# Moving one multiply of the FFN's block quantiser from VectorE to GpSimd

**Trace summary.** One profiled execution on the slowest core, in us unless ns is written; L12 is line 12 of the kernel. 1 busy time (PEld: TensorE's weight loads), 2 busy tenths in 40 slices (PEclk: granted clock), 3 DMA queues, 4 the chain that ended last, 5 costly groups with the idle time before them and its releaser, 6 DMA issues.

```text
span 1241.4 us, 35485 instructions
## 1 busy us (share of the span) xinstructions
PE 1129.1 (91%) x14019; PEld 704.4 (57%) x14019; DVE 1107.8 (89%) x2074; ACT 1008.7 (81%) x1319; POOL 792.9 (64%) x911
## 2 busy tenths in 40 slices
PE   1579787699999999999999999999999999998766
PEld 0356332166666666666666666666666666667645
DVE  6787667599999999999999999999999999874787
ACT  3344666599999999999999999999999999776733
POOL 4651772057776777667776777677767776893541
PEclk9888999699999999999999999999999999999978
DMA  4000977624050505314050523325051422000000
GB/s 122 1 1 23 347 290 227 173 38 105 9 113 3 112 5 110 82 33 99 15 113 2 113 54 60 75 40 112 2 112 28 87 50 40 3 2 2 2 9 26
DMA packets 68709, 88.11 MB, mean 71 GB/s; under 512 B 42112, under 2 KB 51264, under 8 KB 68544
## 3 DMA queue, kind: packets, MB, share of 16 engines
q1 hardware_dynamic: 68544, 85.84, 28.2%
HBM read 58.36 MB, written 27.33 MB: 69 GB/s over the span
## 4 chain that ended last, share of the span: by engine, by line
PE 78%; DVE 9%; ACT 4%; POOL 4%; DMA 2%; issue 2%; SPq 1%; ACTq 0%; POOLq 0%; DVEq 0%
PE ps L1339 27%; PE ps L1360 20%; PE ps L1290 11%; PE ps L1364 9%; PE ps L1182 3%; POOL arena L517 2%; PE ps L1157 1%; DMA q_lo<-arena 1%; DVE arena L1041 1%; DVE arena L837 1%; PE ps L1426 1%; PE ps L1312 1%; ACT arena L605 1%; DVE arena L871 1%; DVE arena L1002 1%
## 5 line engine op out<-in xcount | busy, mean ns | idle before, releaser
L721 ACT ACTIVATE arena<-ps,shift 128x1024 f32<-128x1024 f32 x512 | 568.9, 1115 | 42.2 <-PE ps L1339 35.2
L1026 DVE TENSOR_TENSOR arena<-arena 128x768 f16<-128x768 f32 (+1 forms) x512 | 583.1, 1141 | 13.3 <-ACT arena L721 13.3
L517 POOL TENSOR_TENSOR arena<-arena 128x256 f16<-128x256 f32 (+1 forms) x512 | 337.5, 660 | 285.9 <-ACT arena L721 285.9
L1360 PEld LDWEIGHTS ps<-arena 128*128 128x128 bf16 x4096 | 358.9, 97 | 113.6 <-issue 78.8
L1339 PE MATMUL ps<-arena 64*128 64x512 f16 x3328 | 404.8, 378 | 0.4 <-DMA arena<-mrow 0.4
L1360 PE MATMUL ps<-arena 128*128 128x129 f16 x4096 | 397.6, 222 | 4.1 <-POOL arena L517 3.3
L1364 PE MATMUL ps<-arena 128*128 128x65 f16 x4096 | 387.7, 193 | 0.3 <-issue 0.3
L1002 DVE CUSTOM_DVE_ANT_0 arena<-ps,arena 128x512 f32<-128x512 f32 x512 | 349.6, 683 | 34.0 <-PE ps L1298 27.1
L1364 PEld LDWEIGHTS ps<-arena 128*128 128x128 f16 x4096 | 362.7, 98 | 0.5 <-issue 0.5
L702 ACT ACTIVATE arena<-ps 128x512 f32<-128x512 f32 x512 | 304.2, 594 | 40.9 <-PE ps L1290 26.8
L1339 PEld LDWEIGHTS ps<-arena 64*128 64x128 f16 x3328 | 161.5, 95 | 168.4 <-issue 3.8
(11 more groups left out here) (139 smaller groups left out, 1036.4 us busy)
## 6 DMA issues: line engine op xcount, KB each, us to landing
arena<-q_hi SPq DMA_DIRECT2D x64, 256.0 KB, 5.2
v_all<-arena SPq DMA_DIRECT2D x16, 516.0 KB, 2.7
arena<-v_all SPq DMA_DIRECT2D x16, 516.0 KB, 10.1
arena<-dk_hi SPq DMA_DIRECT2D x32, 256.0 KB, 4.1
arena<-q_lo SPq DMA_DIRECT2D x32, 256.0 KB, 6.1
arena<-dk_lo SPq DMA_DIRECT2D x32, 256.0 KB, 6.7
q_hi<-arena SPq DMA_DIRECT2D x8, 512.0 KB, 4.2
dk_hi<-arena SPq DMA_DIRECT2D x8, 512.0 KB, 3.7
```

The source lines that it names most:

```text
L517: nc.gpsimd.tensor_tensor(pl[:, r, 0:n], pf[:, r, 0:n], pf[:, r, 0:n].bitcast(BF16)[:, 1::2], ALU.subtract).then_inc(split_p, 1)
L721: nc.scalar.activation(pf[:, s % RING, :].rearrange("p (b c) -> p b c", b=2), ps[:, 2 * (s % 2):2 * (s % 2) + 2, :], ACT.Exp, scale=DK ** ...
L1026: nc.vector.tensor_tensor(pl[:, r, n:2 * QW], pf[:, r, n:2 * QW], pf[:, r, n:2 * QW].bitcast(BF16)[:, 1::2], ALU.subtract).then_inc(split_ ...
L1360: nc.tensor.matmul(o, pf[:, r, cols].bitcast(BF16)[:, 1::2], vt, start=(k == 0 and i == 0 and q % 2 == 0), stop=False, skip_group_check=True)
```

**Starting point.**

| | value |
|---|---|
| median of 3 runs | 1238.81 us (1238.14 to 1241.41) |
| the profiled execution: its own time | 1243.19 us |
| the profiled execution: span of the trace | 1241.4 us |
| granted TensorE clock, mean | 0.968 of full speed |
| busy: PE, DVE, ACT, POOL | 1129.1, 1107.8, 1008.7, 792.9 us |
| the chain that ended last, shares: PE, DVE, ACT, POOL | 78%, 9%, 4%, 4% |
| the 16 codes multiplies on VectorE (L871), median of one | 892 ns |

**Computes.**

```python
def fp4_quant_dequant(x):                  # blocks of 16 along the last dim
    xb = x.reshape(shape[:-1] + (shape[-1] // BLOCK, BLOCK))
    scale = jnp.maximum(jnp.max(jnp.abs(xb), axis=-1, keepdims=True) / 6.0, 1e-12)
    xn = xb / scale
    idx = jnp.searchsorted(_MID, jnp.abs(xn))
    return (_GRID[idx] * jnp.sign(xn) * scale).reshape(shape)
def ffn(x, w_gate, w_up, w_down):          # D = 128, FF = 352
    h = silu(fp4_linear(x, w_gate)) * fp4_linear(x, w_up)
    return fp4_linear(h, w_down)
x = y                                      # (1, 2048, 128)
x = x + 0.5 * ffn(layernorm(x), ...)
x = x + attention(layernorm(x), ...)       # 16 heads of 64
x = x + 0.5 * ffn(layernorm(x), ...)
```

**Modification.** In groups 4 to 7 and 9 to 15 GpSimd does the multiply h * (1/scale). `hq` becomes two buffers. In these groups VectorE computes the scales of group g+1 ahead of the rounding of group g, where before they came after it; GpSimd does the multiply of g+1 ahead of `scale_h(g)`. `abs_h(g)` now waits for the rounding of g-1.

```diff
-        sil, hbuf, hq, hd = (A(2 * FF) for _ in range(4))
+        sil, hbuf, hd = (A(2 * FF) for _ in range(3))
+        hq = [A(2 * FF) for _ in range(2)]
...
+        def pool_codes(g):
+            return g % PAIRS >= 4 or g > PAIRS
+
+        def inverses(g):
+            return sum(pool_codes(a) for a in range(g + 1))
...
+            def codes_h(g):                                    # GpSimd
+                if not pool_codes(g):
+                    return
+                pool.wait_ge(h_inv, inverses(g))
+                blocks = lambda z: z.rearrange("p (b c) -> p b c", c=QB)
+                nc.gpsimd.tensor_tensor(blocks(hq[g % 2]), blocks(hbuf), hinv[g % 2].unsqueeze(2).broadcast_to([P, HB, QB]),
+                                        ALU.mult).then_inc(h_codes, 1)
...
             for i in range(PAIRS - 1):
+                codes_h(i + 1)
                 scale_h(i)
...
+                codes_h(PAIRS + i + 1)
                 scale_h(PAIRS + i)
...
             def abs_h(g):
                 act.wait_ge(h_codes, g + 1)
-                nc.scalar.activation(ps[:, 6:8, 0:FF], tiles(hq, 2), ACT.Abs, scale=2.0 ** 22).then_inc(h_abs, 1)
+                if g:
+                    act.wait_ge(h_neg, g)
+                nc.scalar.activation(ps[:, 6:8, 0:FF], tiles(hq[g % 2], 2), ACT.Abs, scale=2.0 ** 22).then_inc(h_abs, 1)
...
                 blocks = lambda z: z.rearrange("p (b c) -> p b c", c=QB)
-                block_scale(blocks(hbuf), ham[g % 2], hsc[g % 2], hinv[g % 2])
-                nc.vector.tensor_tensor(blocks(hq), blocks(hbuf), wide(hinv[g % 2], HB), ALU.mult
+                block_scale(blocks(hbuf), ham[g % 2], hsc[g % 2])
+                if pool_codes(g):
+                    nc.vector.reciprocal(hinv[g % 2], hsc[g % 2]).then_inc(h_inv, 1)
+                    return
+                link(nc.vector.reciprocal(hinv[g % 2], hsc[g % 2]))
+                nc.vector.tensor_tensor(blocks(hq[g % 2]), blocks(hbuf), wide(hinv[g % 2], HB), ALU.mult
                                         ).then_inc(h_codes, 1)
...
                 for i in range(PAIRS - 1):
                     gate(g0 + i + 1)
+                    if pool_codes(g0 + i + 1):
+                        codes_h(g0 + i + 1)
                     round_h(g0 + i)
                     if i:
                         residual(g0 + i - 1, i - 1)
-                    codes_h(g0 + i + 1)
+                    if not pool_codes(g0 + i + 1):
+                        codes_h(g0 + i + 1)
```

More of the change, by code:

```diff
@@ L213, in macaron_kernel @@
             sem("h_codes"), sem("h_abs"), sem("h_neg"), sem("h_taken"), sem("pad_h"))
-        gu_turned, hq_last = sem("gu_turned"), sem("hq_last")
+        gu_turned, hq_last, h_inv = sem("gu_turned"), sem("hq_last"), sem("h_inv")
         x_turned, xt_ready = sem("x_turned"), sem("xt_ready")
@@ L833, in wide, with block_scale @@
                 return a.unsqueeze(2).broadcast_to([P, nb, QB])
-            def block_scale(src, am, scale, inv):
+            def block_scale(src, am, scale, inv=None):
                 link(nc.vector.tensor_reduce(am, src, AX.X, ALU.max, apply_absolute_value=True))
                 link(nc.vector.tensor_scalar(scale, am, SIXTH, TINY, ALU.mult, ALU.max))
-                link(nc.vector.reciprocal(inv, scale))
+                if inv is not None:
+                    link(nc.vector.reciprocal(inv, scale))
             def codes_x(a, b):
@@ L876, in round_h @@
                 dve.wait_ge(h_abs, g + 1)
-                link(nc.vector.scalar_tensor_tensor(out=tiles(hq, 2), in0=ps[:, 6:8, 0:FF], scalar=MAGIC,
-                                                    in1=tiles(hq, 2), op0=ALU.max, op1=ALU.add))
+                link(nc.vector.scalar_tensor_tensor(out=tiles(hq[g % 2], 2), in0=ps[:, 6:8, 0:FF], scalar=MAGIC,
+                                                    in1=tiles(hq[g % 2], 2), op0=ALU.max, op1=ALU.add))
                 if g:
@@ L882, in round_h @@
                 nc.vector.scalar_tensor_tensor(out=tiles(hd, 2), in0=ps[:, 6:8, 0:FF], scalar=MAGIC,
-                                               in1=tiles(hq, 2), op0=ALU.max, op1=ALU.subtract).then_inc(h_neg, 1)
+                                               in1=tiles(hq[g % 2], 2), op0=ALU.max, op1=ALU.subtract).then_inc(h_neg, 1)
             def residual(g, i):
```

**Effect.** New time over old: 1.0082, so slower.

The changed kernel takes 1249.95 us (median of 4 runs, 1248.96 to 1250.61) against 1238.54 us (1238.14 to 1241.41): 11.4 us between the medians, a ratio of 1.0082 with a 95% interval of 1.0069 to 1.0095. It is slower, by less than one per cent but clear of the noise. By the ratio, 0.82% of the time, it is 10.2 us. The predicted time was 1246 us, the range 1240.5 to 1253.

What follows compares the result with a forecast made beforehand. The prediction took a two-group loop through all engines, 13.15 us in the new order, as the bound: about 4.8 us for the second FFN and 2.3 us for the first, some 7 us in all, giving 1246 us, range 1240.5 to 1253.

Steps and rivals of the forecast that it cites:

- VectorE's 0.89 us less a group is no gain: VectorE, eleven groups: losing the 0.89 us codes multiply would save about ten microseconds if VectorE alone counted, which it does not.
- the loop over two groups: Rounding through GpSimd, TensorE and ScalarE to the product: from about 11.3 us to 13.15 us, 0.6 to 0.7 us more a group.
- "4.8 us" for the second FFN: Second FFN: about 4.8 us added over seven iterations of the longer two-group loop.
- could lower its granted clock and add to this: TensorE: more idle time could lower its granted clock and add to the slowdown; no size given.
- "2.3 us" for the first FFN: First FFN: about 2.3 us added over four iterations of the longer two-group loop.
- GpSimd's multiply fits while VectorE rounds and costs nothing: GpSimd: its new multiply, estimated at 1.4 us, fits during VectorE's rounding and should cost nothing.
- the order is what costs: VectorE: the new order puts about 1.7 us of scales between product and next rounding, lengthening the two-group loop.
- The way to the faster side: Silu ends early enough to hide the scales, only ScalarE's order binds: 1237 us, or 1232; faster given 0.1.

**Why the prediction was right, and what it had too small.**

The main cause of the measured slowdown is the new order on VectorE. The scales of the next group (about 1.6 us) now stand between the product h and the rounding, in a loop that runs over two groups through GpSimd, TensorE and ScalarE and back to the product. In the steady groups, at full clock, two groups take 12.55 us instead of 11.86 us, 0.35 us more for each, and over the second FFN VectorE's products wait 12.5 us for silu instead of 2.3 us. The longer waits also let TensorE's clock fall to half, and the two groups around one such fall took 15.83 us instead of 12.32 us. The new order is slow with the multiply on either engine: with it left on VectorE, where it also slowed GpSimd's scaling from 1.39 to 1.97 us, the kernel was 1.37% slower, against 0.82% for the whole change.

With small matmuls added in TensorE's waits in the second FFN, so that its clock mostly stayed up, the whole change cost 0.45% and the order alone 0.39%, while the same matmuls left the kernel before as it was (ratio 1.0, 0.9984 to 1.0016). So of the 10.2 us about 4.6 us came back with the clock (by the two intervals between about 1.6 and 7.5 us, an estimate). The other 5.6 us are not all the loop: by the traces they hold 1.6 us of a fall that stayed, GpSimd's scaling 1.7 and 1.2 us late in two groups of the second FFN, and the first FFN, where nothing held the clock. No run measures these parts one by one.

Point by point:

- That VectorE's 0.89 us less a group is no gain: right. Its busy time fell by 11.4 us, and it spent the time waiting: in the second FFN the products waited 12.5 us for silu, 2.3 us before.
- That the loop over two groups becomes the limit, since silu came only 0.6 us ahead of the product: right, and the trace has exactly this chain. Its size was forecast too large: 13.15 us for two groups, 0.6 to 0.7 us more for each, while 12.55 us was measured at full clock, 0.35 us more for each. The rounding starts 2.41 us behind the product, not 2.6, because it need not wait for the reciprocal to complete. The transposed tile was copied out 0.21 us earlier, because silu no longer ran just ahead of the copy, and the second copy 0.13 us earlier again, because the absolute values (`abs_h`) ahead of it no longer waited for VectorE's multiply.
- "4.8 us" for the second FFN, seven iterations of that loop: 7.55 us in the traces, 5.2 us with the added matmuls. That 4.8 and 5.2 lie close is luck: seven times 0.35 us is 2.4 us (an estimate), and the rest came from what the forecast had at nothing, the clock and GpSimd's queue. The same holds for the total: a loop forecast at nearly twice its size made up for part of what they cost. The clock was named ("could lower its granted clock and add to this") and given no price. A warning was there: TensorE's gap between gate_up and down was 2.59 us at clock 1.00, and at the start of the second FFN of the kernel before a gap of 3.9 us had ended at half clock, with a down product of 2.93 us instead of 1.60. The change stretched the gap to 3.33 us in one of two steady groups, which kept the clock, and to 3.58 us in an earlier group, which lost it.
- "2.3 us" for the first FFN: 0.3 us in the two profiled executions, and 0.7 us against a second trace of before. Both traces of before have a fall of the clock in its first group. In a trace of before where that fall didn't come (nothing was added to the first FFN there), it took 44.18 us instead of 47.47; the changed one took 48.05 us in a trace without that early fall, since its clock fell later, in group 3. So the cost there is between 0.3 and 3.9 us, depending on which executions are compared. That is the likeliest reason why the timed medians lie 11.4 us apart and the traces 7.2; no run isolates it.
- That GpSimd's multiply fits while VectorE rounds and costs nothing: right for the steady groups (1.39 us, done before the rounding ends), not where GpSimd still has layer-norm work in its fixed order. There the multiply came behind that work and in front of the scaling, which started behind the end of the rounding by 1.1 us in group 4 and 2.0 us in group 9, both 0.1 us before. With the added matmuls it was late in groups 9 and 10 (1.7 and 1.2 us), and TensorE waited for it.
- That the order is what costs: moving the multiply alone, with the scales in their old place, was as slow as the whole change (ratio 1.0084). VectorE then waits 1.57 us for GpSimd in a steady group, and a group takes 6.47 us instead of 5.93. The order was changed to hide that handover, and each choice lengthens one loop.
- The way to the faster side, silu early enough to hide the scales: it did not come about. Silu ends only 0.03 us ahead of the product in the steady groups.

**What to carry to other kernels.**

When a group's work goes round several engines, take work off the busiest engine only after writing down the loops that close over one and two groups: here the busiest engine ran at 5.93 us a group, and two other loops stood, added up from the rows of before, at about 5.7 and 5.8. A reorder that puts 1.6 us between two links of such a loop costs more than 0.9 us of work saved. And where TensorE idles in short gaps, look up which gaps already ended at half clock: a loop that stretches a neighbouring gap towards that length may pay for the wait and then for the slow matmuls. Last, moving an operation within an engine's order also moves what it runs beside on the others: here the same multiply, left on VectorE but started next to GpSimd's scaling, made the scaling 0.58 us longer.

**What the runs showed of the hardware that was not expected.**

- Within the second FFN of the changed kernel the clock fell after a gap of 3.58 us in which TensorE was busy 1.29 us, and not after gaps of 3.33 us with 1.29 us of work or, in the kernel before, 2.59 us with 1.25 us. With the multiply alone moved, one gap of 3.07 us with 1.20 us of work kept the clock and the next, with 0.97 us of work, lost it.
- Six small matmuls a group (two sets of three, 0.83 us a set) kept the clock at 1.00 in all but the last stretch of that FFN, and the price of the change in it went from 7.55 to 5.2 us. The added work cost 0.5 us over two groups of the kernel before (12.40 against 11.86 us) and nothing in the changed one (12.58 against 12.55 us).
- GpSimd's scaling, 128x704 in fp32, took 1.97 us instead of 1.39 us when VectorE's multiply of the same size (0.88 us) had started 0.15 us ahead of it. When the scaling had started first, the multiply took 1.97 us instead of 0.89 us (with the multiply left on VectorE in the new order and small matmuls added).
- The small scale operation on VectorE, 128x44 in fp32, took 0.39 us in the steady groups of before and 1.00 us in the first, each time while GpSimd's 1.39 us scaling ran, and 0.19 us in the changed kernel with GpSimd quiet. That VectorE and GpSimd exclude each other for a whole instruction in such cases is what the Trainium skill says in "SBUF — State Buffer", section "Who interferes with whom"; these rows agree.
